# Ten tables looked up by one-hot products and sixteen gathered, programs written out, and a tower that spans two groups

**Profile.** How to read it: one execution, slowest core, us unless ns; L and a number is a source line. 1 busy time by engine, 2 the same in 40 slices (tenths; PEclk the granted TensorE clock), 3 DMA queues, 4 the chain that set the end, 5 groups by cost and what they waited for, 6 DMA issues and landing times.

```text
span 423.6 us, 13911 instructions
## 1 busy us (share of the span) xinstructions
PE 324.6 (77%) x5760; PEld 287.9 (68%) x5760; DVE 216.9 (51%) x899; ACT 126.7 (30%) x241; POOL 290.3 (69%) x312
## 2 busy tenths in 40 slices
PE   0766776994838986899569987799649978598677
PEld 0765755873738965897468966797549967597555
DVE  4998585405282418950768238740794238600340
ACT  2443022341212341334214431334223342133312
POOL 4777777777777777777777777777777777774000
PEclk9996997996677997999969996899998999699669
DMA  7996332122243222422234223322243222221000
GB/s 205 277 259 167 83 95 60 50 69 53 59 118 74 65 55 65 119 70 63 63 97 101 62 59 90 90 67 64 61 114 79 65 58 54 53 53 39 5 2 0
DMA packets 21015, 34.77 MB, mean 82 GB/s; under 512 B 6405, under 2 KB 14477, under 8 KB 20951
## 3 DMA queue, kind: packets, MB, share of 16 engines
q0 software_dynamic: 9728, 19.94, 18.5%
q1 hardware_dynamic: 11026, 13.68, 11.9%
q10 hardware_dynamic: 196, 0.24, 0.3%
HBM read 33.82 MB, written 0.01 MB: 80 GB/s over the span
## 4 chain that ended last, share of the span: by engine, by line
POOL 64%; issue 22%; PE 10%; DMA 2%; DVE 1%; ACT 0%
POOL rows L349 64%; PE lookup_ps L372 2%; PE rows_ps L386 2%; PE gram_ps L403 1%; PE mlp_ps L430 1%; DMA index<-in_ids_cols 1%; DVE work L621 1%; PE mlp_ps L436 1%; PE lookup_ps L483 1%; PE rows_ps L490 1%; PE mlp_ps L483 1%; DMA rows<-in_tbl,index 1%; PE mlp_ps L428 0%; PE gram_ps L496 0%; PE mlp_ps L441 0%
## 5 line engine op out<-in xcount | busy, mean ns | idle before, releaser
L349 POOL DMA_INDIRECT rows<-in_tbl,index x304 | 289.5, 952 | 96.2 <-issue 92.3
L599 DVE TENSOR_SCALAR one_hot<-ids_all,row_number 125x256 fp32r<-125x256 int32 x448 | 139.1, 383 | 41.8 <-PE lookup_ps L372 37.0
L372 PE MATMUL lookup_ps<-one_hot,part_hi 125*128 125x256 f32 x448 | 125.8, 315 | 25.5 <-issue 13.0
L372 PE MATMUL lookup_ps<-one_hot,part_lo 125*128 125x256 f32 x448 | 119.1, 301 | 0.0
L372 PEld LDWEIGHTS lookup_ps<-one_hot,part_hi 125*128 125x128 f32 x448 | 95.2, 213 | 29.7 <-issue 25.0
L372 PEld LDWEIGHTS lookup_ps<-one_hot,part_lo 125*128 125x128 f32 x448 | 95.2, 213 | 0.5
L236 DVE COPY work<-gram_ps 128x416 f32<-128x416 f32 x16 | 9.5, 592 | 143.1 <-PE gram_ps L403 143.1
L403 PE MATMUL gram_ps<-features 128*32 128x26 f32 x4096 | 55.4, 198 | 35.2 <-issue 26.4
L386 PE MATMUL rows_ps<-ident,rows 128*128 128x128 f32 x304 | 50.9, 313 | 34.7 <-DMA rows<-in_tbl,index 32.6
L403 PEld LDWEIGHTS gram_ps<-features 128*32 128x32 f32 x4096 | 46.8, 114 | 45.0 <-issue 33.6
L386 PEld LDWEIGHTS rows_ps<-ident,rows 128*128 128x128 f32 x304 | 39.0, 158 | 41.5 <-DMA rows<-in_tbl,index 20.6
(11 more groups left out here) (45 smaller groups left out, 101.7 us busy)
## 6 DMA issues: line engine op xcount, KB each, us to landing
ids_all<-in_ids_rows SPq DMA_DIRECT2D x49, 128.0 KB, 3.2
rows<-in_tbl,index POOLq DMA_INDIRECT x304
rows<-in_tbl SPq DMA_DIRECT2D x4, 448.0 KB
work<-in_tbl SPq DMA_DIRECT2D x3, 448.0 KB
dense_t<-in_dense_cols SPq DMA_DIRECT2D x8, 128.0 KB, 2.4
ids_all<-in_ids_rows SPq DMA_DIRECT2D x1, 768.0 KB, 8.3
w2s<-in_w SPq DMA_DIRECT2D x1, 512.0 KB
w1z<-in_w SPq DMA_DIRECT2D x2, 240.0 KB
```

Source lines behind the costliest of these rows:

```text
L349: nc.gpsimd.indirect_dma_start(rows[:, slot, i, :], None, tables[f], bass.IndirectOffsetOnAxis(ap=index[:, tile * NG + i:tile * NG + i + 1 ...
L372: mm = nc.tensor.matmul(out, table[:, c, :], one_hot[:, g % ONE_HOT_SLOTS, c - part[0], :], start=(c == 0 and table is part_hi[u]), stop=( ...
L599: ins = nc.vector.tensor_scalar(one_hot[:, g % ONE_HOT_SLOTS, c - part[0], :], ids_all[0:ROWS, u, :], row_number[0:ROWS, kind, c:c + 1], N ...
```

**Starting point.**

| | before |
|---|---|
| median of runs, us | 424.48 |
| the profiled execution, us | 425.56 |
| span of its trace, us | 423.6 |
| mean granted TensorE clock | 0.899 |
| TensorE matmul busy, us | 324.6 (77%) |
| VectorE busy, us | 216.9 (51%) |
| ScalarE busy, us | 126.7 (30%) |
| GpSimd busy, us | 290.3 (69%) |
| chain that ended last | GpSimd 64%, issue 22%, TensorE 10%, DMA 2% |
| row transposes on TensorE (304 records) | 50.9 us |
| pair products on TensorE (4096 records) | 55.4 us |

**Computes.**

```python
e = jnp.stack([tbl_0[ids[:, 0]], tbl_1[ids[:, 1]], ..., tbl_25[ids[:, 25]]], axis=1)
combined = jnp.concatenate([dense_features[:, None, :], e], axis=1)      # 2048 x 27 x 128
interactions = jnp.einsum('bnd,bmd->bnm', combined, combined)
z = jnp.concatenate([dense_features, interactions[:, _TRIU_I, _TRIU_J]], axis=1)   # 351 pairs
h = jnp.concatenate([z, dense_features], axis=1)
h = jnp.maximum(h @ W_top1 + b_top1, 0.0)     # 607 x 512
h = jnp.maximum(h @ W_top2 + b_top2, 0.0)     # 512 x 256
y = h @ W_top3                                # 256 x 1
```

**Change tried.** Tables 0, 2 and 3 (1250 rows, 10 slices each) move from the gathered ones to the one-hot ones: 86 slices per group in place of 56, and 256 gathers in place of 304. The one-hot ring holds 8 granules of two slices. All engines' programs are written out, with no loop. Layers 2 and 3 of a group run two groups later, beside the first three lookups, and layer 1 is put between the banks of pair products of the next group. All product copies and the copy of y move to ScalarE. The features of a sample are stored 27 wide without padding, and the pairs are kept in columns of the triangle. At the start the gathers of tiles 1 to 3 each wait for two more staged tables to be split. The last group runs the tower of the one before ahead of the row transposes of its second tile.

The core of the diff (left out: the splitting at the start, the loads, the semaphores' bookkeeping, and the tail after the last products, which keeps its form):

```diff
+LAST = GROUPS - 1
 RING = 4
-QUAD = 4
-SLOT = P // QUAD
...
-ONE_HOT = [5, 7, 9, 11, 13, 20, 25]
+ONE_HOT = [5, 7, 9, 11, 13, 20, 25, 0, 2, 3]
 GATHERED = [f for f in range(TABLES) if f not in ONE_HOT]
 NG, NO = len(GATHERED), len(ONE_HOT)
 ORDER = [0] + [1 + f for f in GATHERED] + [1 + f for f in ONE_HOT]
 TGROUPS = -(-NG // 4)
-BANK_QUADS = 16
-QBANKS = TILE // QUAD // BANK_QUADS
-TURNS_AFTER = [range(0, 2), range(2, TGROUPS)]
-MAXSLICE = 4
-ONE_HOT_SLOTS = 7
...
+SLOTS = 8
+AHEAD = 3
...
+ZCOLS = [range(1, 15), range(15, 22), range(22, 27)]
+ZSLICES = len(ZCOLS)
+ZROWS = [sum(cols) for cols in ZCOLS]
+ZWIDTH = [n + BLOCK - cols[-1] for n, cols in zip(ZROWS, ZCOLS)]
+ZAT = [sum(ZWIDTH[:c]) for c in range(ZSLICES)]
+_rest = [(1, 15), (2, 22), (1, 16), (2, 23), (1, 17), (2, 24), (1, 18), (2, 25), (1, 19), (2, 26), (1, 20), (1, 21)]
+TURN_ORDER = [x for i, b in enumerate(ZCOLS[0]) for x in [(0, b)] + _rest[i:i + 1]]
...
+def step_at(kind, n, job):
+    if kind == "layer2":
+        return steps_before(job + 2) + n
+    if kind == "layer3":
+        return steps_before(job + 2) + N2
+    first = steps_before(job + 1) + (N2 + 1 if job else 0)
+    return first + n if kind == "pairs" else first + ZSLICES + n
...
-        one_hot = sb("one_hot", [ROWS, ONE_HOT_SLOTS, MAXSLICE, GROUP], F32R)
-        features = sb("features", [P, GROUP, SLOT])
+        one_hot = sb("one_hot", [ROWS, SLOTS, 2, GROUP], F32R)
+        features = sb("features", [P, GROUP, NODES])
...
-        def over_groups(engine, body):
-            body(0, 0, True, False)
-            body(0, 1, False, False)
-            with engine.Fori(1, GROUPS // 2 - 1) as turn:
-                body(turn, 0, False, False)
-                body(turn, 1, False, False)
-            body(GROUPS // 2 - 1, 0, False, False)
-            body(GROUPS // 2 - 1, 1, False, True)
...
-                if tile == 2:
-                    pool.wait_ge(lo_ready, NO)
+                if 1 <= tile < RING:
+                    pool.wait_ge(lo_ready, 2 * tile)
...
-                        c = s * TILE + (BANK_QUADS * r + w) * QUAD + j
-                        mm = nc.tensor.matmul(gram_ps[r][j * SLOT:(j + 1) * SLOT, w * (NODES - 1):(w + 1) * (NODES - 1)],
-                                              features[:, c, :], features[:, c, PAD:SLOT - 1], start=True, stop=True)
+                    for j in range(4):
+                        c = s * TILE + j * BLOCK + r * BANK_QUADS + w
+                        mm = nc.tensor.matmul(gram_ps[r][j * BLOCK:j * BLOCK + SIDE, w * SIDE:(w + 1) * SIDE],
+                                              features[:, c, 0:SIDE], features[:, c, 1:NODES], start=True, stop=True)
...
+            for group in range(GROUPS):
+                even, odd = 2 * group, 2 * group + 1
+                for u in range(EARLY if group == 1 else 0, NO):
+                    lookup(group, u)
+                    if group >= 2 and u < 2:
+                        layer2(u, group - 2)
+                    if group >= 2 and u == 2:
+                        layer3(group - 2)
+                    if group >= 1 and u in (4, 5):
+                        turn_rows(even, 2 * (u - 4))
+                        turn_rows(even, 2 * (u - 4) + 1)
+                    if group >= 1 and u >= NO - ZSLICES:
+                        pairs(u - (NO - ZSLICES), group - 1)
+                if group == 0:
+                    for q in range(TGROUPS):
+                        turn_rows(even, q)
+                    gram(even, 0)
+                    lookup(1, 0, True)
+                    gram(even, 1)
+                    lookup(1, 1, True)
+                    lookup(1, 2, True)
+                    for q in range(TGROUPS):
+                        turn_rows(odd, q)
+                    gram(odd, 0)
+                    lookup(1, 3, True)
+                    gram(odd, 1)
...
+                elif group < LAST:
+                    gram(even, 0)
+                    layer1(0, group - 1)
+                    gram(even, 1)
+                    layer1(1, group - 1)
+                    for q in range(TGROUPS):
+                        turn_rows(odd, q)
+                    gram(odd, 0)
+                    layer1(2, group - 1)
+                    gram(odd, 1)
+                    layer1(3, group - 1)
+                else:
+                    gram(even, 0)
+                    layer1(0, group - 1)
+                    gram(even, 1)
+                    layer1(1, group - 1)
+                    layer1(2, group - 1)
+                    layer1(3, group - 1)
+                    layer2(0, group - 1)
+                    layer2(1, group - 1)
+                    layer3(group - 1)
...
+            def copy_products(tile, r):
+                act.wait_ge(gram_done, 2 * tile + r + 1)
+                if tile == 0 and r == 0:
+                    act.wait_ge(lo_ready, NO)
+                if tile >= 2 and r == 0:
+                    act.wait_ge(products_turned, (tile - 1) * SIDE)
+                g = tile % 2 * QUADS + r * BANK_QUADS
+                nc.scalar.copy(products[:, :, g:g + BANK_QUADS],
+                               gram_ps[r][:, 0:BANK_QUADS * SIDE].rearrange("p (w m) -> p m w", m=SIDE)).then_inc(gram_copied, 1)
...
+            def turn_products(tile):
+                s = tile % 2
+                dve.wait_ge(gram_copied, 2 * tile + 2)
+                for c, b in TURN_ORDER:
+                    if b > ZCOLS[c][0]:
+                        dve.wait_ge(products_turned, tile * SIDE + TURN_ORDER.index((c, b - 1)) + 1)
+                    at = ZAT[c] + sum(range(ZCOLS[c][0], b))
+                    nc.vector.transpose(by_sample[:, s, at:at + BLOCK], products[:, b - 1, s * QUADS:(s + 1) * QUADS]
                                         ).then_inc(products_turned, 1)
-            def copy_y(group, src, first):
-                dve.wait_ge(step_done["layer3"], group + 1)
-                if not first:
-                    dve.wait_ge(y_stored, group * 16)
-                nc.vector.tensor_copy(y_row[:].rearrange("p (b g j) -> p b j g", g=BLOCK, j=QUAD),
-                                      src[0:1, 0:GROUP].rearrange("p (b j g) -> p b j g", j=QUAD, g=BLOCK)).then_inc(y_copied, 1)
-            def body(turn, odd, first, last):
-                group = turn * 2 + odd
-                if not first:
-                    turn_products(group - 1, 1)
-                for g in range(ONE_HOT_SLOTS, 0 if early(turn, odd) else NGRAN):
-                    make_one_hot(group, g, first)
-                    if first:
-                        split_after(g)
-                if first:
+            for group in range(GROUPS):
+                if group == 0:
+                    for u in range(NO):
+                        for g in range(first_granule[u], first_granule[u + 1]):
+                            make_one_hot(0, g)
+                        lower_part(u)
+                    for g in range(SLOTS):
+                        make_one_hot(1, g)
+                    turn_products(0)
+                    for g in range(SLOTS, first_granule[EARLY]):
+                        make_one_hot(1, g)
                     dve.wait_ge(w1d_landed, 32)
-                    nc.vector.tensor_tensor(w1d[:], w1d[:], dense_t[:].rearrange("p i s -> p (i s)"), ALU.add).then_inc(w1d_ready, 1)
-                    for g in EARLY_FIRST:
-                        make_one_hot(1, g, False)
-                def multiply(s, r):
-                    beside = s * QBANKS + r
-                    if first:
-                        for g in EARLY_BESIDE[beside]:
-                            make_one_hot(1, g, False)
-                    elif not last:
-                        for g in ONE_HOT_BESIDE[beside]:
-                            make_one_hot(group + 1, g, False)
-                    if beside == TURN_BESIDE:
-                        turn_products(group, 0)
-                    if r == 1:
-                        copy_products(dve, nc.vector.tensor_copy, 1, group, s, first)
-                for_tiles(at_start(turn) or last, lambda s, q: None, multiply)
-                if not first:
-                    copy_y(group - 1, mlp_ps[STEP_AT["layer3", 0] % 2], (at_start(turn) and odd == 1))
-            over_groups(nc.vector, body)
-            turn_products(GROUPS - 1, 1)
-            copy_y(GROUPS - 1, last_layer3, False)
+                    nc.vector.tensor_tensor(w1d[:], w1d[:], w2s[:, 0:H1 // H2, :].rearrange("p c n -> p (c n)"), ALU.add
+                                            ).then_inc(w1d_ready, 1)
+                else:
+                    turn_products(2 * group - 1)
+                    done = max(SLOTS, first_granule[EARLY] if group == 1 else 0)
+                    for g in range(done, NGRAN):
+                        make_one_hot(group, g)
+                    if group < LAST:
+                        for g in range(SLOTS):
+                            make_one_hot(group + 1, g)
+                    turn_products(2 * group)
```

(181 more changed lines are left out.)

399 lines of the change are left out of this document (159 added, 240 removed).

**Estimate beforehand.** TensorE, no longer the gathers, was to set the time all along. The terms summed as 424.5 - 30 - 10 - 8 + 57 - 17 - 4 = 412.5 us; forecast 412 us, range 396 to 431.

**After the run.** Slower: a run takes 0.95% more time than it did.

The changed kernel takes 426.35 us (median of 13 runs, 424.98 to 429.2) against 423.77 us before (13 runs, 418.19 to 425.44). The ratio is 1.0095, with a 95% interval of 1.006 to 1.013: about one per cent slower. It is taken from the fast runs of each kernel alone, and so is a little above 426.35 / 423.77 = 1.006. The forecast was 412 us, faster.

The account below looks back on a forecast made before the run.

Parts of the forecast that it names:

- The waits for gathered rows: TensorE's waits for gathered rows, 32.6 us before the change: nearly all were to go, -30 us.
- The loop's gaps: TensorE's 13.0 us idle for issue before lookups, taken for turns of the loop: written-out programs give back about 10 us.
- the clock's term: TensorE's clock rises from 0.90 to about 0.95 over the old 325 us of work, with fewer waits: -17 us.
- the slices: TensorE's lookups: 240 added slices of two matmuls each, 0.24 us a slice at best, +57 us.
- the row transposes: On TensorE, 48 row transposes go away at 0.167 us each, -8 us.
- VectorE at no price: VectorE's one-hot slices: 74 us more, about 282 us busy, below TensorE except in the first group; no term in the sum.
- Layer 1 between the banks: Layer 1 between TensorE's product banks hides copies and short stalls, perhaps -4 us.
- The case for slower: TensorE's clock stays at 0.90, loop gaps stay: about 449 us at worst, near 435 if half holds; slower given 0.22.

**Why the prediction was wrong.**

**The main cause.** The change took away a bound of 47.7 us per group (38 gathers at 1.256 us) and put TensorE's own program of 47.6 us in its place: 28.2 us of lookups with what lies between them, and 19.4 us of pair products, layer 1 and row transposes. Three tables cost 30 slices of lookup per group, 30 x 2 x 0.12 = 7.2 us at the full clock. With the new program and only seven tables looked up, the gathers bound and the kernel took 419.9 us; with eight, 405.6; with the ten of the change, 426.4. So the move went past the point where the two bounds meet. That the gathers had ceased to bind shows in a run that left 192 of the 256 out: 419.8 us. That TensorE did bind shows in a run without the lookup's low-part products: 404.2 us. The forecast had TensorE set the time after the change, and that was right; it added up changes to totals and never set the new period beside the old one.

**The waits for gathered rows.** The prediction took 30 us off; 32.6 us of such waits went. Right.

**The loop's gaps.** It took 10 us off, reading all 13.0 us of issue before lookups as turns of the loop. That reading was wrong in part: 5.2 us of them lay in the first group, ahead of the loop, and gaps of that kind are still there (5.3 us); the loop's own three gaps, 7.9 us, went. The Trainium skill (Runtime: NRT & Kernel Launch, section Instruction fetch mechanics) says that a taken branch to instructions that have not been fetched stalls the engine, and that kernels therefore prefer unrolling; the trace fits, with 4.8 us of idle time at the loop's turn and none in the written-out program, though no run here took the loop out alone.

**The step that failed, first part: the clock's term.** The forecast for TensorE's busy time was +57 us for the slices, -8 for the row transposes and -17 for a clock of 0.95 in place of 0.90, so +32 us. Measured: +39.8 us, although the clock rose further, to 0.968. Without the clock's term the forecast is +49, so in all some 9 us came back and not 17. The slices were priced about right: the lookups kept TensorE busy for 131.2 us before and 188.7 after, +57.5 (though the lookups had a little of the clock's gain too, and in a steady group 86 slices take 22.5 us and not 86 x 0.24 = 20.6). But the -17 was taken over all 325 us of old work, as if all of it ran slower by the mean clock, and the tower did not: a matmul of its second layer takes 380 ns in both kernels, one of the lookup 301 to 315 ns before and 288 to 300 after. The tower's three large groups of matmuls grew from 83.1 to 89.3 us. TensorE stood idle for 58.8 us in place of 99.0. The Trainium skill (TensorE: Matmul & The Clock Gate, section Loop structure matters more than you think) has TensorE fall to the slower clock behind long waits for DMA; this trace agrees: behind the 8.3 us wait for rows that ended at 128 us in the kernel before, lookup matmuls start 0.21 us apart and not 0.12.

**The step that failed, second part: VectorE at no price.** The prediction said that VectorE "stays below TensorE except in the first group". Its total of 282 us was right (276.4 us), but the sum held nothing for the first group, nor for VectorE's place in the order of work. In the first group VectorE sets the pace, 3.75 us for a table of 8 slices and 4.4 us for one of 10, so that the three new tables are 13 us more of its work; the group took 74.6 us in place of 67.9. Gaps before its lookups came to 12.4 us in place of 5.2 (those put down to high parts and to issue together), waits for one-hot matrices to 6.9, the wait for the last transposes rose from 0.6 to 4.2, and 2.7 us of issue before layer 1 are new: some 20 us that the sum did not hold.

**Layer 1 between the banks** was given 4 us. Idle time before the pair products fell by 18.6 us (26.4 to 7.8), and with the banks put side by side again the changed kernel took 455.5 us, 29 us more. This term was 14.6 us too small, and that error, which went the lucky way, hid most of what VectorE cost.

**VectorE in the steady groups.** In the lookup stage it is busy for 26.9 of the 28.2 us: it can make only 16 slices ahead, so its idle time beside the products can't be used. This cost the changed kernel little, since TensorE is full there too, but it is a second bound 1.3 us behind the first. With half of the lookup's matmuls left out, the gain stopped at 22 us for that reason; with a ring of 48 slices added, the same kernel went from 404.2 to 362.7 us.

**The sum.** Idle time was to fall by 44 us and fell by 40.2; busy time was to grow by 32 and grew by 39.8. The two misses, 3.8 and 7.8 us, are the 12 us between the forecast of 412 and a time equal to that before. The two traces have equal spans, while the ratio of 1.0095 puts the changed kernel about 4 us behind; where those lie one trace of each can't show.

**The case for slower** was named with a cold clock and unchanged loop gaps; neither came. Its working had a slip too: halfway between 412.5 and 449 us lies 431 and not 435 us, and 435 would be outside the stated range. Slower came instead through what fed the lookups and through a clock term that was too large. The chances, 0.74 for faster, gave too little weight to the fact that a new bound was coming up close behind the old one.

**What to carry to other kernels.**

When work moves from one engine to another, work out the period of each engine's own program per step and move only as far as the two meet; here, in the new program, the eighth table took 14 us off (419.9 to 405.6), and the ninth and tenth together put 21 us back (426.4). Compare engines stage by stage and not by their totals: an engine at 65% of the span can be full in the only stage in which it is allowed to work, and set the pace of the start; the depth of its ring says how much of the other stages it can use. Short matmuls in long runs are worth breaking up with long ones: doing the opposite cost 29 us here. And read a wait's named releaser against the time at which that releaser was done: the waits put down to ScalarE's high parts ended when VectorE's low part did.

**What the runs showed of the hardware.**

A run of 256 records of small matmuls (26 x 26 results, 128 partitions) ran into idle time put down to issue, 1.2 us in the middle of a tile; with eight long matmuls between two banks most of it went (7.8 us in the changed kernel, 25.0 us with the banks side by side). What the gap is was not measured; supply of instructions is a guess. The section of the Trainium skill on instruction fetch named above calls the cost of crossing a block of instructions mostly hidden; if the gaps are fetches, these runs show a place where it isn't, 25.0 us in all.

A bank of 128 such records took 1.7 to 1.8 us while gathers were under way and 1.3 to 1.4 us when they were not, at the same granted clock (1.00). VectorE's compares, with one tensor from SBUF and one column as scalar, took 380 ns each beside gathers and 358 ns mostly without. The Trainium skill (SBUF — State Buffer, section Who interferes with whom) says that DMA never contends with a compute engine for SBUF; whatever the path, gathers cost both engines time here, and leaving 192 of them out was worth 6.5 us though TensorE had waited for none. The run took the transfers away together with GpSimd's work of issuing them, so it doesn't show which of the two costs the time.
